# Cross attention as one sequence of 64 units, with probability halves turned by DMA

## The diff under test

The 64 units of all four batches become one unrolled sequence. The exponential is lifted by a constant factor of 2^14 (bias ln 2^14, which the division removes). ScalarE casts the probabilities to float16 and GpSimd stores the remainder as a second float16 half; both halves are turned by one transposing DMA per unit into a buffer that TensorE reads. The values are held as three bf16 parts side by side with one column of ones (49 columns), so that a head takes two one-pass matmuls (high and low half), and VectorE sums the three parts. Three buffers hold probabilities, halves and turned halves; values follow scores by four units. The turn of the next batch's norm and its query projection are put into units 8 to 11 and 12 to 15 of a batch, in the two PSUM banks shared with the turned tile and the projection. The output bias is added to x by GpSimd ahead of time; keys and queries are double-buffered.

```diff
+    PARTS = 3
+    WIDTH = PARTS * HD + 1
+    KEEP = 3
+    MIX_LAG = 4
+    TAIL = 8
+    LIFT = math.log(float(1 << 14))
...
+        V = sb("V", [Z, B, H, WIDTH], BF16)
+        QT = [sb(f"QT{i}", [P, DC, S], F32) for i in range(2)]
+        probs = [sb(f"probs{i}", [P, 2, 4, Z], F32) for i in range(KEEP)]
+        halves = [sb(f"halves{i}", [P, 2, HC, P], F16) for i in range(KEEP)]
+        probsT = [sb(f"probsT{i}", [P, 2 * HC, P], F16) for i in range(KEEP)]
...
+        NORM_FILL = {8 + k: k for k in range(4)}
+        Q_FILL = {12 + k: k for k in range(4)}
...
@@ sync @@
+                for u in range(ALL):
+                    if u >= KEEP:
+                        sp.wait_ge(mixed.sem, mixed.at(u - KEEP + 1))
+                    sp.wait_ge(probs_low.sem, probs_low.at(u + 1))
+                    sp.dma_start_transpose(probsT[u % KEEP][:], halves[u % KEEP][:].rearrange("p a h z -> p (a h z)"))\
+                        .then_inc(turned[u % KEEP].sem, 16)
...
@@ gpsimd @@
+                def low(u):
+                    g.wait_ge(probs_high.sem, probs_high.at(u + 1))
+                    g.tensor_tensor(halves[u % KEEP][:, 1, :, 0:Z], probs[u % KEEP][:].rearrange("p a h z -> p (a h) z"),
+                                    halves[u % KEEP][:, 0, :, 0:Z], ALU.subtract).then_inc(probs_low.sem, 1)
...
@@ tensor @@
+                def mix_values(u):
+                    b, ch = u // U, u % DC
+                    t.wait_ge(turned[u % KEEP].sem, turned[u % KEEP].at(16 * (u // KEEP + 1)))
...
+                    for h in range(HC):
+                        for part in range(2):
+                            last = t.matmul(mix_at(u)[:, h, :], probsT[u % KEEP][0:Z, part * HC + h, :],
+                                            V[:, b, ch * HC + h, :], start=part == 0, stop=part == 1)
...
+                for u in range(ALL + TAIL):
+                    b, at = u // U, u % U
+                    if u < ALL:
+                        scores(u)
+                    if u >= 7 and u % 2 and (u - 7) // 2 < TILES:
+                        filled_before(u)
+                        turn_mix((u - 7) // 2)
+                    if 0 <= u - MIX_LAG < ALL:
+                        mix_values(u - MIX_LAG)
+                    if u >= 8 and u % 2 == 0:
+                        filled_before(u)
+                        project((u - 8) // 2)
+                    if b + 1 < B and (at in NORM_FILL or at in Q_FILL):
+                        if u % 2:
+                            t.wait_ge(added.sem, added.at((u - 9) // 2 + 1))
+                        else:
+                            t.wait_ge(mixT_ready.sem, mixT_ready.at((u - 8) // 2 + 1))
+                    if b + 1 < B and at in NORM_FILL:
+                        turn_norm(b + 1, NORM_FILL[at], fill_bank(at))
+                    if b + 1 < B and at in Q_FILL:
+                        columns(b + 1, Q_FILL[at], fill_bank(at))
...
@@ scalar @@
+                def exps(u):
+                    a.wait_ge(lowered.sem, lowered.at(u + 1))
+                    a.activation(probs[u % KEEP][:], probs[u % KEEP][:], ACT.Exp, bias=lift[:, 0:1])\
+                        .then_inc(probs_ready.sem, 1)
+
+                def high(u):
+                    a.wait_ge(probs_ready.sem, probs_ready.at(u + 1))
+                    if u >= KEEP:
+                        a.wait_ge(turned[u % KEEP].sem, turned[u % KEEP].at(16 * (u // KEEP)))
+                    a.activation(halves[u % KEEP][:, 0, :, 0:Z], probs[u % KEEP][:].rearrange("p a h z -> p (a h) z"),
+                                 ACT.Copy).then_inc(probs_high.sem, 1)
...
+                for u in range(ALL + TAIL):
+                    before, at_before = (u - 1) // U, (u - 1) % U
+                    if before + 1 < B and at_before in NORM_FILL:
+                        move_norm(before + 1, NORM_FILL[at_before], fill_bank(at_before))
+                    if before + 1 < B and u and at_before in Q_FILL:
+                        move_queries(before + 1, Q_FILL[at_before], fill_bank(at_before))
+                    if u >= 8 and u % 2 == 0:
+                        mixT_copy((u - 8) // 2)
+                    if u < ALL:
+                        exps(u)
+                        high(u)
...
@@ vector @@
+                def maximum(u):
...
+                    if u >= KEEP:
+                        v.wait_ge(probs_low.sem, probs_low.at(u - KEEP + 1))
+                    v.tensor_tensor(probs[u % KEEP][:], scores_at(u),
+                                    row_max[u % 2][:].unsqueeze(3).to_broadcast([P, 2, 4, Z]),
+                                    ALU.subtract).then_inc(lowered.sem, 1)
+
+                def normalize(u):
+                    ch, tile = u % DC, u // DC
+                    v.wait_ge(mixed.sem, mixed.at(u + 1))
+                    v.reciprocal(inv_sum[u % 2][:], mix_at(u)[:, :, PARTS * HD]).then_inc(inverted.sem, 1)
+                    v.tensor_reduce(group_sum[u % 2][:], mix_at(u)[:, :, 0:PARTS * HD]
+                                    .rearrange("p h (r e) -> p h e r", r=PARTS), AXIS.X, ALU.add)\
+                        .then_inc(parts_added.sem, 1)
...
+                for u in range(ALL + TAIL):
+                    b, at = u // U, u % U
+                    if u < ALL:
+                        maximum(u)
...
+                    if u >= 9 and u % 2:
+                        add((u - 9) // 2)
+                    if 0 <= u - MIX_LAG - 1 < ALL:
+                        normalize(u - MIX_LAG - 1)
+                    if b + 1 < B:
+                        if at < 4:
+                            stats(b + 1, 2 * at)
+                            stats(b + 1, 2 * at + 1)
+                        if 1 <= at < 5:
+                            aggregate(b + 1, 2 * at - 2)
+                            aggregate(b + 1, 2 * at - 1)
+                        if 6 <= at < 10:
+                            apply(b + 1, 2 * at - 12)
+                            apply(b + 1, 2 * at - 11)
```

More of the change, by code:

```diff
@@ L526, in stage_context_attention @@
     U = DC * TB
+    ALL = U * B
+    TILES = TB * B
+    PARTS = 3
[4 more added lines that the diff above has]
+    LIFT = math.log(float(1 << 14))
     loaded = c("weights_loaded")
+    cleared = c("pads_cleared")
     kv_summed = c("kv_summed")
-    kv_ready = c("kv_ready")
+    keys_ready = c("keys_ready")
+    values_ready = c("values_ready")
+    v_split = [c(f"v_part{i}") for i in range(PARTS)]
+    v_left = c("v_left")
     spread = c("keys_spread")
@@ L532, in stage_context_attention @@
     q_ready = c("q_ready")
+    biased = c("biased")
     scored = c("scored")
@@ L537, in stage_context_attention @@
     probs_ready = c("probs_ready")
-    turned = c("turned")
-    probsT_ready = c("probsT_ready")
+    probs_high = c("probs_high")
+    probs_low = c("probs_low")
+    turned = [c(f"turned{i}") for i in range(KEEP)]
     mixed = c("mixed")
     inverted = c("inverted")
+    parts_added = c("parts_added")
     normalized = c("normalized")
@@ L546, in stage_context_attention @@
     added = c("added")
-    residual = c("residual")
     with ExitStack() as ctx:
@@ L558, in stage_context_attention @@
         keys = sb("keys", [P, DC, B * Z], F32)
[L559 to L563, removed]
+        spread_keys = [sb(f"spread_keys{i}", [P, DC, HC, Z], F32) for i in range(2)]
+        values = sb("values", [Z, B, H, HD], F32)
+        V = sb("V", [Z, B, H, WIDTH], BF16)
[3 more added lines that the diff above has]
+        probsT = [sb(f"probsT{i}", [P, 2 * HC, P], F16) for i in range(KEEP)]
         row_max = [sb(f"row_max{i}", [P, 2, 4], F32) for i in range(2)]
         inv_sum = [sb(f"inv_sum{i}", [P, HC], F32) for i in range(2)]
+        group_sum = [sb(f"group_sum{i}", [P, HC, HD], F32) for i in range(2)]
         mix = [sb(f"mix{i}", [P, D], F32) for i in range(2)]
         mixT = sb("mixT", [P, DC, P], F32)
+        lift = sb("lift", [P, 1], F32)
         LOADS = 8
@@ L593, in _, with spread_out @@
             @block.gpsimd
             def _(g):
[L595 to L599, removed]
+                for i in range(KEEP):
+                    g.memset(halves[i][:, :, :, Z:P], 0.0).then_inc(cleared.sem, 1)
+                def spread_out(b):
+                    g.wait_ge(keys_ready.sem, keys_ready.at(DC))
+                    g.wait_ge(scored.sem, scored.at(U * (b - 1)))
@@ new lines, in _ @@
+                norm_pool(g, n, 0, False)
+                spread_out(0)
+                for u in range(ALL):
+                    b, at = u // U, u % U
+                    low(u)
+                    if at in (2, 3, 4, 5):
+                        rows = X[:, TB * b + 2 * (at - 2):TB * b + 2 * (at - 2) + 2, :]
+                        g.wait_ge(n.normed.sem, n.normed.at(TB * (b + 1)))
+                        g.wait_ge(loaded.sem, loaded.at(16 * LOADS))
+                        g.tensor_tensor(rows, rows, bo[:].unsqueeze(1).to_broadcast([P, 2, D]), ALU.add)\
+                            .then_inc(biased.sem, 1)
```

(164 more changed lines are left out.)

88 lines of the change are left out of this document (37 added, 51 removed).

## The program it belongs to

```python
def _L0_xattn_ref(attend_from, attend_to, w_q, b_q, w_kv, b_kv, w_out, b_out):
    ...
    qry = (attend_from @ w_q + b_q).reshape(B, S, H, d)
    kv = attend_to @ w_kv + b_kv
    key, val = jnp.split(kv, 2, axis=-1)
    ...
    logits = jnp.einsum('bshd,bzhd->bhsz', qry, key)
    mask = jnp.triu(jnp.ones((S, Z), dtype=logits.dtype)) * MASK_VAL
    logits = logits - mask
    attn = jax.nn.softmax(logits, axis=-1)
    out = jnp.einsum('bhsz,bzhd->bshd', attn, val).reshape(B, S, F)
    return out @ w_out + b_out
```

## Where the time went without the edit

| what | value |
|---|---|
| median of 3 runs | 4438.68 us (4425.27 to 4438.88) |
| profiled execution, its own time | 4445.76 us |
| its span | 4444.0 us |
| mean granted TensorE clock | 0.918 of full speed |
| TensorE busy over the span | 3780.7 us (85%) |
| VectorE busy | 3103.1 us (70%) |
| ScalarE busy | 2735.3 us (62%) |
| stretch 501 to 586 us, the last batch of the stage: TensorE busy | 79.76 of 85 us |
| same stretch: VectorE, ScalarE, GpSimd busy | 40.21, 36.15, 0.00 us |
| same stretch: granted TensorE clock | 0.91 |

### One profiled run, no edit

One profiled execution on the slowest core, in us unless ns is written; L12 is line 12 of the kernel. 1 busy time (PEld: TensorE's weight loads), 2 busy tenths in 40 slices (PEclk: granted clock), 3 DMA queues, 4 the chain that ended last, 5 costly groups with the idle time before them and its releaser, 6 DMA issues. The chain is left out here.

```text
span 4444.0 us, 68854 instructions
## 1 busy us (share of the span) xinstructions
PE 3780.7 (85%) x22736; PEld 3042.9 (68%) x22736; DVE 3103.1 (70%) x6366; ACT 2735.3 (62%) x4019; POOL 1683.3 (38%) x911
## 2 busy tenths in 40 slices
PE   6798942416999999999999999995888898879999
PEld 4577741113677777777777777774777676769998
DVE  4545558786787888778877878884778787743337
ACT  3333434866787787778777878882566576433443
POOL 0000020000776667667666767771211202062005
PEclk9999965658999999999999999997898999879999
DMA  1000000002687778778787878884000000323224
GB/s 45 14 1 0 0 19 1 0 0 69 132 144 136 140 141 142 138 136 149 135 142 134 147 135 149 153 153 74 1 2 1 1 2 1 129 90 103 75 72 145
DMA packets 1138972, 361.21 MB, mean 81 GB/s; under 512 B 1075030, under 2 KB 1132503, under 8 KB 1137367
## 3 DMA queue, kind: packets, MB, share of 16 engines
q1 hardware_dynamic: 1132503, 340.33, 39.6%
q0 software_dynamic: 6144, 16.79, 1.1%
HBM read 49.00 MB, written 39.58 MB: 20 GB/s over the span
## 5 line engine op out<-in xcount | busy, mean ns | idle before, releaser
L1977 DVE TENSOR_REDUCE d_neg_max<-psum 128x1 f32<-128x1024 f32 x512 | 625.2, 1221 | 336.2 <-PE psum L1718 333.5
L1864 ACT ACTIVATE psum<-psum,d_bias 128x1024 f32<-128x1024 f32 x512 | 558.2, 1090 | 384.4 <-DVE d_bias L1981 384.0
L1718 PE MATMUL psum<-d_KH,d_QH 128*128 128x512 f32 x2048 | 682.5, 414 | 15.1 <-POOL d_KL L1685 7.9
L1718 PE MATMUL psum<-d_KL,d_QH 128*128 128x512 f32 x2048 | 638.0, 393 | 0.0
L1718 PE MATMUL psum<-d_KH,d_QL 128*128 128x512 f32 x2048 | 636.4, 392 | 0.0
L1986 DVE SCALAR_TENSOR_TENSOR d_halves<-psum,d_halves 128x1024 f16<-128x1024 f32 x512 | 622.6, 1216 | 15.3 <-ACT d_halves L1871 14.6
L1871 ACT ACTIVATE d_halves<-psum 128x1024 f16<-128x1024 f32 x512 | 521.0, 1018 | 3.2
L1718 PEld LDWEIGHTS psum<-d_KH,d_QH 128*128 128x128 f32 x2048 | 362.7, 188 | 142.6 <-issue 73.6
L1718 PEld LDWEIGHTS psum<-d_KL,d_QH 128*128 128x128 f32 x2048 | 385.2, 188 | 86.8
L1718 PEld LDWEIGHTS psum<-d_KH,d_QL 128*128 128x128 f32 x2048 | 385.1, 188 | 86.7
L1685 POOL TENSOR_TENSOR d_KL<-d_KC,d_KH 128x1024 fp32r<-128x1024 f32 x128 | 307.6, 2404 | 338.2 <-ACT d_KH L1860 330.2
(11 more groups left out here) (456 smaller groups left out, 8271.9 us busy)
## 6 DMA issues: line engine op xcount, KB each, us to landing
f_weights_raw<-in_L_ffn_packed_dram SPq DMA_DIRECT2D x10, 1088.0 KB, 15.8
f_tile<-expert_rows SPq DMA_DIRECT2D x71, 128.0 KB, 2.2
f_expert_out<-f_tile SPq DMA_DIRECT2D x71, 128.0 KB, 1.7
d_probsT<-d_halves SPq DMA_TRANSPOSE x512, 4.3
f_tile<-f_kept_rows SPq DMA_DIRECT2D x64, 128.0 KB
expert_rows<-d_group_mixT SPq DMA_DIRECT2D x7, 1024.0 KB, 11.5
residual_stream<-in_x_dram SPq DMA_DIRECT2D x4, 1024.0 KB, 9.2
f_kept_rows<-residual_stream SPq DMA_DIRECT2D x4, 1024.0 KB, 8.5
```

What stands on the lines that cost most here:

```text
L1718: last = t.matmul(scores_at(u)[:, cols], q_part[:, ch, j * P:(j + 1) * P], k_part[hh % 2][:, ch, cols], start=k == 0, stop=k == 5)
L1864: a.activation(scores_at(u), scores_at(u), ACT.Exp, bias=bias[u % 2][:, 0:1])\
L1977: v.tensor_reduce(neg_max[u % 2][:], scores_at(u), AXIS.X, ALU.max, negate=True)\
```

## Timing with the edit

The edit saved 2.4% of the run time.

| | before | after |
|---|---|---|
| median of runs | 4438.45 us (4 runs) | 4330.75 us (4 runs, 4322.76 to 4338.51) |
| ratio to before, 95% interval | 1 | 0.9764 [0.9738, 0.979] |
| profiled execution, its span | 4445.76, 4444.0 us | 4338.51, 4336.5 us |
| mean granted TensorE clock | 0.918 | 0.912 |

The kernel is 2.4% faster, about 105 us by the ratio.

The account below looks back on a forecast made before the run. TensorE bounds units inside a batch, a drained pipeline the boundaries; 64 units at 4.0 to 4.1 us (260 us) plus 20 us fill and tail against about 355 us, stated saving about 77 us: 4361 us, range 4333 to 4395.

Parts of the forecast that it names:

- TensorE set the pace inside a batch: Units of the stage before the change: TensorE bounds them, with turns 69.5 and value products 121.8 us of its busy time.
- the pipeline drained for about 30 us at three boundaries: Between batches before the change: about 30 us without scores, from 487.95 to 518.4 us, three times in the stage.
- the transposes land in 4.3 us: Transposing DMA per unit: the later stage's same kind lands in 4.3 us, so a lag of four units should hide it.
- 355 us less 260 and 20: Stage from first scores to last add: about 355 us before; after, 260 us for 64 units plus 20 us fill and tail.
- 4.0 to 4.1 us: Average time per unit over all 64 units of the changed stage, giving 260 us.
- others at 4 to 5: Units with interleaved norms and queries: 4 to 5 us, sharing two banks with turns and projection and waiting for DVE's add.
- Fill and tail: Start and end of the unit sequence in the changed stage: 20 us on top of the 64 units.
- 16 one-pass products, my estimate 1.1 us: Value products of a unit on TensorE: half the passes, 1.1 us against 1.9 before.
- near 3.1 us a unit: VectorE's work per unit: 0.8 + 0.8 us plus about 1.5 us for sums, division and adds.
- about 3.0: TensorE's work per unit after the change: about 3.0 us.
- The strongest way to slower: Transposes queue at over 5.5 us a unit, TensorE's clock drops: stage about 375 us, kernel 4460 us; slower given 0.03.

## Looking back

### Why the prediction was nearly right, and which term was off

**What the time came from.** The distance from the first to the last subtraction of the stage, split into the three boundaries between batches and the 60 distances inside them:

| | three boundaries | inside, 60 units | sum |
|---|---|---|---|
| before | 94.6 us | 242.6 us | 337.2 us |
| turns by DMA and one-pass products, batches one after another | 86.7 us | 181.0 us | 267.7 us |
| overlap of the batches, turns and f32 products on TensorE | 26.7 us | 262.5 us | 289.2 us |
| both (the change) | 17.9 us | 216.9 us | 234.8 us |

The main cause is both halves of the change together. The turns by DMA and the one-pass products relieve TensorE, which set the pace of the units (58.04 of 59.70 us busy in the last batch), and the next batch's norm and queries are put between units, which closes the gaps of 31.5 us at the boundaries. With the boundaries put back the kernel took 0.9867 of the time before, with the turns and products put back on TensorE 0.9909, with both changed 0.9764. Neither half carries the gain alone. By the distances in the stage the two together gave 102 us, less than the 69 and 48 us of each alone: the work of the boundary has to go somewhere, and between the units it takes back more than half of what they had won (242.6 to 181.0, then up to 216.9 us). A part of that is the batch before, whose last values and additions now run beside the first units of the next: the last batch, which holds no work for a next one, takes 45.4 us in place of 40.7. The kernel times are too coarse to show this overlap of the two gains. Turns by DMA and one-pass products were put back only together, so how the 69 us divide between these two is not shown.

**Forecast: faster, by 77 us.** It was faster by about 105 us (4330.75 against a forecast of 4361 and a low end of 4333). The direction and the mechanism were right: TensorE set the pace inside a batch, the pipeline drained for about 30 us at three boundaries, and the transposes land in 4.3 us, mostly hidden behind the lag of four units. (The sum as it was given, 355 us less 260 and 20, makes 75 us and not 77.)

**The step that was off: one average pace, "4.0 to 4.1 us", for all 64 units.** It is right for the two middle batches, which prepare the next one: 64.8 / 16 = 4.05 us and 65.1 / 16 = 4.07 us. That it came out there is partly luck: the forecast put a unit without queries or norm turns near 3.1 us and others at 4 to 5, and the first eight units of these batches took 3.8 to 3.9 us, while the other eight took 4.3. VectorE also does the next batch's norm in the first ten; in the last batch, which has no norm to do, the first eight took 3.15 us. But the last of the four batches prepares nothing and runs at 45.4 / 15 = 3.03 us, which is worth 16 x 1.0 = 16 us, and the first batch, which starts on an empty pipeline, took 59.6 us, 5 us less. Fill and tail were taken as 20 us; from the first scores (241.15 us) to the end of the last addition (494.48 us) pass 253.3 us; less 64 units at the measured mean of 3.73 us (238.7) that leaves 14.6 us. The three together are 26 us, nearly the whole distance between the 280 us of the forecast and the measured 253.

**The value products of a unit, "16 one-pass products, my estimate 1.1 us".** They take 0.57 us. With the products issued twice, 0.98 us a unit, the trace shows 7.6 us more in the stage, 4 us of it in the first batch: TensorE, busy for 34.49 of the last batch's 45.50 us, has room for most of it. The weight loads of the products, f32 before and float16 after (duration ns min/median/max, first and last start us):

```profile
L663 PEld LDWEIGHTS psum<-b_values,b_probsT x1024: 186/192/338, 250.3 to 589.8; 77*128 77x128 f32 x171
...
L703 PEld LDWEIGHTS psum<-b_V,b_probsT x1024: 94/96/152, 253.3 to 489.4; 77*128 77x128 f16 x171
```

The Trainium skill, "TensorE: Matmul & The Clock Gate", section "Weight-path perf modes — Fast Weight Load (FWL) and DoubleRow", says that a faster weight load is on when there are 128 weights and their type is not f32. The trace agrees with the direction: 192 ns a load before, 96 ns after.

**VectorE (DVE) at "near 3.1 us a unit", TensorE (PE) at "about 3.0".** Both were too high for units without work for a next batch: over two units of the last batch, 456.07 to 461.82 us, VectorE is busy for 5.09 and TensorE for 4.84 of 5.75 us, 2.5 and 2.4 us a unit. Neither of them alone sets the pace of 2.88 us there. With VectorE's sum over the value parts left out (and the two lower parts of the values with it), 0.51 us a unit, the time was 4331.9 us and the last batch as long as before. What holds that pace is a ring of handovers over two units (subtraction, exponential, cast, copy of the turned tile, projection, scores, maximum), 5.75 us. With the copy taken out of the ring the pair took 5.62 us, and the kernel's time did not change beyond its noise; what holds the pace there, with VectorE nearly full, was not separated.

**The strongest way to slower that was named: transposes that queue behind the three buffers, starve TensorE and lower its clock, 4460 us.** It did not come: in the whole stage TensorE's value products waited 4.7 us for the DMA and 32.5 us for the division, and the kernel's mean granted clock went only from 0.918 to 0.912.

**What stays open.** The DMA engines show a share of 0.93 in the last batch. With the batches put one after another, eleven transposes issued almost one right behind the other landed 2.6 us apart on average; so the DMA does not set the pace of 2.88 us, and 2.6 us a unit is an estimate, from these landings alone, of where it would. The last four units of a batch, 5.98 us at the longest, became shorter by no more than some 0.1 us each in any run that kept the fills in their places; the trace shows the projection of the queries waiting for VectorE's addition to leave the shared bank (8.6 us in six waits), but a run with a bank of its own was not made.

### What to carry to other kernels

When a loop over batches drains at its ends, measure the gap between the last work of one batch and the first of the next: here it was 31.5 us three times, and closing it alone was worth 48 us of the stage, against 69 us for relieving the engine that bounded the units. Together they gave 102 us and not the sum, since the work of the gap takes up room that the relief makes. And when a stage is made of batches that also prepare their successor, price the last batch by itself.

### What the runs showed of the hardware that was not expected

Two of VectorE's operations became up to four times as long when GpSimd ran next to them: the division, which takes two tensors from SBUF, and the norm's application, which goes from SBUF to SBUF. Operations that read PSUM did not, and neither did the norm's statistics, which read one tensor from SBUF. The first three rows are of the kernel after; the second fence is the run with one value part, where the same division reads PSUM (durations ns min/median/max):

```profile
L875 DVE TENSOR_TENSOR b_mix<-b_group_sum,b_inv_sum x64: 291/293/1179, 258.5 to 490.4; 128x128 f32<-128x128 f32 x64
...
L896 DVE TENSOR_SCALAR b_ln_xn<-residual_stream,b_ln_mean_var,b_ln_rstd x24: 406/408/1402, 263.0 to 406.1; 128x256 f32<-128x256 f32 x24
...
L886 DVE BATCH_NORM_STATS2 b_ln_stats<-residual_stream x24: 404/414/421, 246.1 to 383.1; 128x6 f32<-128x256 f32 x24
```

```profile
L864 DVE TENSOR_TENSOR b_mix<-psum,b_inv_sum x64: 290/291/293, 260.8 to 484.8; 128x128 f32<-128x128 f32 x64
```

The long ones lie beside a GpSimd subtraction or addition of 1.3 us: the norm's application that began at 328.87 us took 1.40 us, next to a GpSimd subtraction from 328.76 to 330.12 us. By the means (387 against 291 ns, 64 times; 647 against 407 ns, 24 times) this is about 12 us of VectorE in the stage. The Trainium skill, "GPSIMD Engine Reference", section "1. Specifications", says that GpSimd shares its SBUF interfaces with VectorE and contends with VectorE instructions that have two SBUF inputs or run in a two-port mode. For the division the rows agree, and the subtraction from PSUM keeps 798 to 801 ns throughout; whether the norm's application ran in such a mode no row shows.

One such stretch also cost clock. Between 329.7 and 333.2 us of the kernel after TensorE stood for 3.51 us, for a division that came behind two of these long applications, and the projection that followed took 2.07 us, against 1.10 us for the same four instructions at 341.98 us. The two stretches, with the granted clock before the last two columns:

```profile
333.73:335.80 2.07, 2.07 (x9) 1.60 (x7) 2.02 (x4) 0.52 (x1) 1.15 (x1) 0.50 0.11 23
...
341.98:343.08 1.10, 1.10 (x8) 0.95 (x7) 1.07 (x2) 0.00 (x0) 0.62 (x1) 1.00 0.20 38
```

A granted clock of 0.50 is the lower of the two levels, 1.2 in place of 2.4 GHz. Over whole batches the granted clock was 0.91 to 0.96 after the change, and 0.98 to 1.00 with the turns and products back on TensorE, where it had almost no idle time.
